# Attention by token halves, with the experts of the first half in pieces between the column products of the second

## The edit

Units are ordered by half: all four groups of half 0, then of half 1. Half 0 is complete after burst 31. Its output product is put at bursts 36 and 38, its transposition at 41 and 42, its router product at 43. From burst 44 on, a piece of the experts of half 0 follows each row tile: 14 of its 16 gate/up pairs and 6 of its 8 down products by burst 63. The Silu of these 14 is g * (tanh(g/2) + 1) / 2, with two VectorE instructions for one. Row tiles get 3 banks from row 176 on and 2 from burst 44, column tiles 2 from burst 44. The heads of a burst's column tiles are ordered so that each uses the other half of the array's rows than the row tile after it. The down weights are loaded and split earlier. The remaining pieces, and all of half 1, follow the last burst.

```diff
-ROW_BANK, COL_BANK, OUT_BANK = (0, 1, 4, 5), (2, 3, 7), 6
+OUT_BANK, SPARE_BANK = 6, 4
+ROW_BANKS = ((0, 1, 4, 5), (0, 1, 5), (0, 1))
+COL_BANKS = ((2, 3, 7), (2, 3))
...
+OUT_AT = (36, 38)
+TURN_AT = (41, 42)
+MOE_BURST = 44
+ROUTE_AT = 43
...
+GATE_ORDER = [(e, i, m) for i in range(IB) for e in range(EXPERTS) for m in range(ET)]
+HALF_GATES = EXPERTS * ET
+TAIL_GATE = HALF_GATES - ET
+def gate_banks(j):
+    return (2, 3) if j > HALF_GATES and j % 2 else (4, 5)
+def down_bank(d, tp):
+    if d < EXPERTS - 2:
+        return 7
+    return ((0, 1) if d % 2 else (7, 6))[tp]
+def first_burst_of(e):
+    return MOE_BURST + ET + 3 * (e - 1)
+def moe_pieces():
+    pieces = {MOE_BURST + m: [("gate", m, 0), ("gate", m, 1), ("up", m, 0), ("up", m, 1)] for m in range(ET)}
+    for e in range(1, EXPERTS - 1):
+        n, j, d = first_burst_of(e), ET * e, e - 1
+        pieces[n] = [("gate", j, 0), ("gate", j, 1), ("up", j, 0), ("up", j, 1)]
+        pieces[n + 1] = [("down", d, 0), ("down", d, 1), ("gate", j + 1, 0), ("gate", j + 1, 1)]
+        pieces[n + 2] = [("up", j + 1, 0), ("up", j + 1, 1), ("down", d, 2), ("down", d, 3)]
+    return pieces
...
+            def silu_of(j):
+                act.wait_ge(gate_full, j + 1)
+                if j >= 4:
+                    act.wait_ge(hmoe_lo_done, j - 3)
+                if j < TAIL_GATE:
+                    act.activation(silu[:, j % 4, :], bank[gate_banks(j)[0]][:], ACT.Tanh, scale=0.5)\
+                        .then_inc(silu_done, 1)
+                else:
+                    act.activation(silu[:, j % 4, :], bank[gate_banks(j)[0]][:], ACT.Silu).then_inc(silu_done, 1)
...
-                for hh in range(GH):
-                    column_tile(n, hh)
-                    if row < UNITS * MAX_TILES:
-                        row_tile(row)
-                        row += 1
+                for turn in range(GH):
+                    column_tile(n, turn)
+                    if turn < len(ROWS_IN[n]):
+                        row_tile(ROWS_IN[n][turn])
+                    if n in MOE_PIECES:
+                        moe_piece(*MOE_PIECES[n][turn])
...
+            def gate_part(j):
+                dve.wait_ge(silu_done, j + 1)
+                dve.scalar_tensor_tensor(out=silu[:, j % 4, :], in0=silu[:, j % 4, :], scalar=1.0,
+                                         in1=bank[gate_banks(j)[0]][:], op0=ALU.add, op1=ALU.mult)\
+                   .then_inc(gate_read, 1)
+            def up_part(j):
+                dve.wait_ge(up_full, j + 1)
+                dve.wait_ge(gate_read, j + 1)
+                dve.scalar_tensor_tensor(out=silu[:, j % 4, :], in0=silu[:, j % 4, :], scalar=0.5,
+                                         in1=bank[gate_banks(j)[1]][:], op0=ALU.mult, op1=ALU.mult)\
+                   .then_inc(hmoe_done, 1)
...
+            for n in range(ALL_BURSTS):
+                u, r = divmod(n, BURSTS)
+                rows_maxima(ROWS_IN[n][0:2])
+                e, phase = divmod(n - first_burst_of(0), 3)
+                of_expert = 1 <= e < EXPERTS - 1
+                if of_expert and phase == 2:
+                    up_part(ET * e + 1)
+                rows_maxima(ROWS_IN[n][2:])
...
+                if of_expert and phase == 0:
+                    gate_part(ET * e)
+                    up_part(ET * e)
+                if of_expert and phase == 1:
+                    weigh(e - 1, range(0, 2))
+                    gate_part(ET * e + 1)
+                if of_expert and phase == 2:
+                    weigh(e - 1, range(2, HT))
...
+            hidden(14)
+            invert_sums(UNITS - 1)
+            turn_back(UNITS - 1)
+            hidden(15)
+            residual3(2)
+            residual3(3)
+            norm_aggr(NORM_ROUTER, 1)
+            norm_apply(NORM_ROUTER, 1, x_tok, n_tok)
+            weigh(6)
+            xT_los(T_ROUTER, 1)
```

More of the change, by code:

```diff
@@ L74 @@
 EARLY_ROWS = (2, 6, 10)
 FIRST_ROWS = MAX_TILES // IB
[L77 to L83, removed]
+FIRST_LATE_ROW = 176
+OUT_AT = (36, 38)
+TURN_AT = (41, 42)
+MOE_BURST = 44
+ROUTE_AT = 43
@@ new lines, in rows_by_burst @@
+def rows_by_burst():
+    at, ranges = AHEAD, []
+    for n in range(ALL_BURSTS):
+        count = min(GH + (GH if n < CATCH_UP else 0), ALL_ROW_TILES - at)
+        ranges.append(range(at, at + count))
+        at += count
+    return ranges
+ROWS_IN = rows_by_burst()
+MOE_PIECES = moe_pieces()
+SILU_AT = {MOE_BURST: (0, 2), MOE_BURST + 1: (1, 2)}
+HI_AT = {MOE_BURST + 1: 0, MOE_BURST + 2: 1}
+LATE_HI_AT = {}
+for e in range(1, EXPERTS - 1):
+    SILU_AT[first_burst_of(e)] = (ET * e, 2)
+    SILU_AT[first_burst_of(e) + 1] = (ET * e + 1, 3)
+    HI_AT[first_burst_of(e) + 1] = ET * e
+    LATE_HI_AT[first_burst_of(e) + 2] = ET * e + 1
@@ L469, in row_bank_of @@
         def row_bank_of(n):
-            return ROW_BANK[n % len(ROW_BANK)]
+            for ring, first in zip(reversed(ROW_BANKS), (ROWS_IN[MOE_BURST].start, FIRST_LATE_ROW, 0)):
+                if n >= first:
+                    return ring[(n - first) % len(ring)]
         def load_group(eng, g, which, loaded=None, tokens=slice(0, TOKENS), halves=range(2)):
@@ L505, in build, with last_row_in, heads_of, slot_of @@
         row_before, last_in = {}, {}
-        for n in range(UNITS * MAX_TILES):
+        for n in range(ALL_ROW_TILES):
             row_before[n], last_in[row_bank_of(n)] = last_in.get(row_bank_of(n)), n
+        def last_row_in(b):
+            return max(n for n in range(ALL_ROW_TILES) if row_bank_of(n) == b)
+        def heads_of(n):
+            upper = [row_of(row)[1] // PH for row in ROWS_IN[n][0:GH]]
+            if not upper:
+                return (0, 2, 1, 3)
+            heads = {0: [0, 1], 1: [2, 3]}
+            order = [heads[1 - half].pop(0) for half in upper]
+            return tuple(order + heads[0] + heads[1])
+        def slot_of(n, hh):
+            return (n * GH + heads_of(n).index(hh)) % P_SLOTS
         col_turns = []
-        for n in range(UNITS * BURSTS):
+        for n in range(ALL_BURSTS):
             if n == 0 or n % BURSTS == BURSTS - 2 and n // BURSTS + 1 < UNITS:
@@ L805, in _, with moe_lo @@
                 lo_parts(split_d[e])
[L806 to L820, removed]
+            for u in range(3):
+                scale_outputs(pool, u)
+                for e in (2 * u + 2, 2 * u + 3):
+                    lo_parts(split_d[e])
+            def moe_lo(j):
+                of, i, m = GATE_ORDER[j]
+                at = slice(i * NB, (i + 1) * NB)
+                pool.wait_ge(hmoe_hi_done, j + 1)
+                pool.tensor_tensor(h_moe[1][:, of % 2, m, at], silu[:, j % 4, :],
+                                   h_moe[0][:, of % 2, m, at], ALU.subtract).then_inc(hmoe_lo_done, 1)
+            scale_outputs(pool, 3)
+            rstds(NORM_ROUTER, 0, 0)
+            scale_outputs(pool, 4)
+            for j in range(4):
+                moe_lo(j)
+            scale_outputs(pool, 5)
+            for j in range(4, 10):
+                moe_lo(j)
+            scale_outputs(pool, 6)
+            for j in range(10, TAIL_GATE):
+                moe_lo(j)
+            moe_lo(TAIL_GATE)
+            rstds(NORM_ROUTER, 1, 0)
+            for j in range(TAIL_GATE + 1, len(GATE_ORDER)):
+                moe_lo(j)
         @block.scalar
@@ L837, in _, with xT_his @@
             act.wait_ge(vectors_loaded, 16)
-            def xT_his(n, i):
+            def xT_his(n, i, chunks=range(KC)):
                 at = slice(i * NB, (i + 1) * NB)
-                for c in range(KC):
+                for c in chunks:
                     k = KC * i + c
@@ L1023, in _ @@
[L1023 to L1026, removed]
-            xT_his(T_ROUTER, 1)
-            for j in range(4, 6):
+                if n in TURN_AT:
+                    xT_his(T_ROUTER, 0, [TURN_AT.index(n)])
+                if n in ROUTE_EXP_AT:
+                    route_exps(0, ROUTE_EXP_AT.index(n))
+            silu_of(14)
+            out_of_unit(UNITS - 1)
+            silu_of(15)
+            hmoe_hi(14)
+            hmoe_hi(15)
@@ L1029, in _ @@
+            xT_his(T_ROUTER, 1)
+            silu_of(16)
+            hmoe_hi(16)
+            silu_of(17)
+            route_exps(1, 0)
+            hmoe_hi(17)
+            route_exps(1, 1)
+            silu_of(18)
+            for j in range(19, len(GATE_ORDER)):
                 silu_of(j)
                 hmoe_hi(j - 1)
[L1033 to L1043, removed]
+            hmoe_hi(len(GATE_ORDER) - 1)
         @block.tensor
@@ L1329, in _, with gate_or_up @@
                     maxima(0)
-            row = AHEAD
-            for n in range(UNITS * BURSTS):
-                u, r = divmod(n, BURSTS)
+            def gate_or_up(j, which, c):
+                e, i, m = GATE_ORDER[j]
+                to = bank[gate_banks(j)[which]][:]
+                w, full = ((wg, gate_full), (wu, up_full))[which]
+                if c == 0:
+                    if j == 0:
```

(95 more changed lines are left out.)

408 lines of the change are left out of this document (201 added, 207 removed).

## What the kernel has to compute

```python
x = x + L1_attn(layernorm(x))
#   q = x@Wq+bq; latent = x@Wl+bl; k = latent@Wk+bk; v = latent@Wv+bv      (16 heads of 16)
#   out = softmax(q k^T * SCALE) v;  out @ Wo + bo
x = x + L1_ffn(layernorm(x))
#   inh = sigmoid(x @ Wr / temperature)                                    (8 experts)
#   w   = exp(-|inh-c|/0.1) * in_zone, or the two best of exp(-|inh-c|/0.3); normalized
#   h   = silu(x @ Wg[e]) * (x @ Wu[e]);  e_out = h @ Wd[e];  out = sum_e w[e] * e_out
```

## The kernel as it stood

| what | us |
| --- | --- |
| time, median of 3 runs | 497.62 (496.95 to 498.49) |
| the profiled execution: its time | 498.37 |
| the profiled execution: span of its slowest core | 496.6 |
| busy in the span: TensorE, VectorE, ScalarE, GpSimd | 428.7, 346.0, 264.9, 153.0 |

### Profiler output for the unedited kernel

How to read it: one execution, slowest core, us unless ns; L and a number is a source line. 1 busy time by engine, 2 the same in 40 slices (tenths; PEclk the granted TensorE clock), 3 DMA queues, 4 the chain that set the end, 5 groups by cost and what they waited for, 6 DMA issues and landing times.

```text
span 496.6 us, 6925 instructions; the slowest of 8 cores (490.6 to 496.6 us)
## 1 busy us (share of the span) xinstructions
PE 428.7 (86%) x2588; PEld 199.1 (40%) x2588; DVE 346.0 (70%) x678; ACT 264.9 (53%) x470; POOL 153.0 (31%) x153
## 2 busy tenths in 40 slices
PE   1698699696687879988889889899889999999997
PEld 1357447274342211212222222123344665566656
DVE  5854839637785998999999999944473873444435
ACT  2665271733643116888888988897724323222240
POOL 2999439951322000020210202110032223222330
PEclk9999889978577756999999999999997999999999
DMA  7993000001001341000000000000000000000002
GB/s 207 273 268 65 1 1 1 0 1 42 1 12 35 76 98 37 24 1 24 0 24 24 1 22 1 24 2 2 1 0 1 1 0 1 0 3 1 0 1 84
DMA packets 16595, 16.92 MB, mean 34 GB/s; under 512 B 2865, under 2 KB 15026, under 8 KB 16562
## 3 DMA queue, kind: packets, MB, share of 16 engines
q1 hardware_dynamic: 16394, 16.37, 12.2%
q10 hardware_dynamic: 168, 0.11, 0.1%
HBM read 12.16 MB, written 1.05 MB: 27 GB/s over the span
## 4 chain that ended last, share of the span: by engine, by line
DVE 39%; PE 36%; ACT 7%; POOL 5%; DMA 5%; SPq 4%; issue 3%; ACTq 0%; DVEq 0%; POOLq 0%
DVE row_max L1652 26%; PE bank L1058 25%; DMA q_stack<-in_L_ffn_Wu_dram 4%; ACT r L1000 3%; SPq L561 3%; DVE r L1449 2%; PE bank L1306 2%; DVE r L1570 2%; PE bank L1294 2%; PE bank L1232 1%; PE bank L1072 1%; PE bank L1316 1%; POOL k_stack L763 1%; POOL rstd L723 1%; POOL x_tok L758 1%
## 5 line engine op out<-in xcount | busy, mean ns | idle before, releaser
L1652 DVE TENSOR_REDUCE row_max<-bank 128x1 f32<-128x512 f32 x256 | 154.5, 677 | 3.8 <-PE bank L1232 3.8
L1000 ACT ACTIVATE r<-bank 128x512 f32<-128x512 f32 x256 | 131.3, 606 | 22.2 <-PE bank L1294 22.1
L1232 PE MATMUL bank<-k_stack,q_stack 64*128 64x512 f16 x256 | 91.8, 422 | 8.2 <-DVE row_max L1652 4.8
L1294 PE MATMUL bank<-q_stack,k_stack 64*128 64x512 f16 x256 | 76.5, 390 | 13.4 <-ACT r L1000 6.6
L1306 PE MATMUL bank<-r 128*32 128x512 f32 x512 | 69.1, 612 | 2.3 <-ACT r L1000 1.3
L819 POOL TENSOR_TENSOR r<-r 128x512 f16<-128x512 f32 x32 | 37.5, 1173 | 79.8 <-ACT r L1020 79.8
L1013 ACT ACTIVATE r<-bank 128x512 f32<-128x512 f32 x32 | 19.0, 597 | 77.3 <-PE bank L1058 77.3
L1724 DVE TENSOR_TENSOR r<-r,bank 128x512 f32<-128x512 f32 x32 | 21.8, 685 | 46.5 <-PE bank L1058 45.3
L1294 PEld LDWEIGHTS bank<-q_stack,k_stack 64*128 64x128 f16 x256 | 18.2, 94 | 85.1 <-ACT r L1000 67.1
L1058 PE MATMUL bank<-xT,wg_hi 128*128 128x512 f16 x128 | 44.2, 387 | 1.0 <-DVE xT L1469 0.7
L1058 PE MATMUL bank<-xT,wu_hi 128*128 128x512 f16 x128 | 43.9, 384 | 0.0
(11 more groups left out here) (224 smaller groups left out, 708.5 us busy)
## 6 DMA issues: line engine op xcount, KB each, us to landing
k_stack<-in_L_ffn_Wg_dram SPq DMA_DIRECT2D x1, 2048.0 KB, 12.4
q_stack<-in_L_ffn_Wu_dram SPq DMA_DIRECT2D x1, 2048.0 KB, 19.7
q_stack<-r SPq DMA_DIRECT2D x18, 64.0 KB, 2.3
k_stack<-r SPq DMA_DIRECT2D x18, 64.0 KB, 2.2
x_tok<-in_L_attn_x_dram SPq DMA_DIRECT2D x4, 256.0 KB, 4.5
wd_hi<-in_L_attn_w_dram SPq DMA_DIRECT2D x1, 1024.0 KB, 10.7
wd_lo<-in_L_attn_w_dram SPq DMA_DIRECT2D x1, 1024.0 KB, 14.1
r<-in_L_ffn_Wd_dram SPq DMA_DIRECT2D x4, 256.0 KB, 2.8
```

Source lines behind the costliest of these rows:

```text
L1000: act.activation(probs[:, tile % P_SLOTS, :], col_bank((exp_done, tile + 1))[:], ACT.Exp, scale=SCALE).then_inc(exp_done, 1)
L1232: pe.matmul(bank[row_bank_of(n)][:], qs[rows, g, hh % PH, it * P:(it + 1) * P], ks[rows, g, hh % PH, jb * NB:(jb + 1) * NB], start=True, s ...
L1294: pe.matmul(col_bank((exp_done, tile + 1))[:], ks[rows, g, hh % PH, jt * P:(jt + 1) * P], qs[rows, g, hh % PH, ib * NB:(ib + 1) * NB], sta ...
L1652: dve.tensor_reduce(row_max[:, u % 2, it, hh, jb:jb + 1], bank[row_bank_of(n)][:], AX_X, ALU.max)\
```

## A guess before measuring

VectorE was taken to pace bursts with row maxima, TensorE the later ones. 53 us off the end, 49 us more in bursts 44 to 63 and 6 us in 36 to 43 gave +2 us, about 500 us, range 483 to 513.

## Timing with the edit

Run time went up by 4.8%.

The kernel after the change takes 521.53 us (520.95 to 523.75) against 497.62 us, a ratio of 1.048 (1.043 to 1.053): 24 us slower, where 500 us with a range of 483 to 513 had been forecast. The profiled execution took 520.95 us, the span of its slowest core is 519.2 us. Ratios leave out executions in a slower state, in which the cores of one die show a lower clock; times are medians of all executions, and leaving those out would move none here by more than 1 us.

The account below looks back on a forecast made before the run.

Parts of the forecast that it names:

- moving 14 gate/up pairs and 6 down products takes 53 us off the end: Behind the last burst: 20 x 2.65 us of expert products leave the end, 53 us less.
- the chain of the second half stays as it was: Behind attention: the chain of half 1 stays there, with no time gained or lost in the sum.
- a burst with pieces takes 4.6 us once the row maxima are done: Last 11 of bursts 44 to 63: column products 0.54, values 1.0, pieces 2.65 us and some loss, 4.6 us each.
- some loss at each change: Bursts with pieces: TensorE loses some time changing between column products, values and expert pieces, within the 4.6 us.
- the 0.54 us for four column products: Bursts with pieces: a burst's four column products cost TensorE 0.54 us of the 4.6 us.
- the first nine bursts with pieces take 5.5 us each: From burst 44: VectorE's four maxima (2.7 us), gate and up parts, weighing and router steps make about 5.5 us a burst.
- bursts 36 to 43 take 6 us more: Bursts 36 to 43: residuals, norm and transposition of half 0 add about 6 us of VectorE, which sets the pace.
- forecast +2 us: Whole kernel: -53 + 49 + 6 = +2 us, about 500 us.
- The way to the other side: Bursts 44 to 63: row and column products run at once, VectorE's work hides; 4.2 us a burst, 484 us in all.

## Looking back

### Why the prediction was wrong

The kernel became 24 us slower (521.53 against 497.62 us) because the 52 us of expert work that left the end came back whole in the bursts, where changes between products of different row shapes took what TensorE time there was to gain, and the early chain of the first half (output product, residual, norm, transposition) and its router steps then came on top with 12 and 7 us, 19 of the 24. The forecast was 2 us slower, 500 us: the side was right, though at 0.47 for slower and 0.43 for faster hardly called, and the size lay outside its range.

- That moving 14 gate/up pairs and 6 down products takes 53 us off the end held: the time behind the last burst fell from 140.7 to 88.4 us, 52.3 us less. That the chain of the second half stays as it was fits this number too.
- That a burst with pieces takes 4.6 us once the row maxima are done failed; it took 5.30 us. Two of its terms were too small by about 0.3 us each. The first is "some loss at each change", 0.4 us in the sum, which measured 0.73. Each turn, a column product and the piece behind it, goes from a product on 64 rows of the array to products on 128 rows and back, and a change costs TensorE about 0.1 us. With column products on all 128 rows in the last eleven bursts, so without these changes, a burst fell to 4.57 us. The second is the 0.54 us for four column products: they took that where two of them ran at once. With a piece behind each they stand alone; at the 0.22 us from one product to the next in the kernel with all 128 rows that makes 0.87 us (an estimate). So a burst came near 4.6 us only with no change at all, and that the two figures meet is luck. With the pieces issued two by two, so with four changes instead of eight and column products in twos, the kernel took 508.14 us instead of 521.53.
- The attention burst without row maxima had taken 2.5 us and the pieces of one cost 2.62 us at what they take behind the last burst; 5.30 us is more than both. So the TensorE time that was to be gained went to the changes of shape and to column products that stand alone: with all pieces put behind the last burst the kernel took 520.79 us, the same within its interval. Two by two, the same pieces between the column products took 12.7 us less than that, so the interleaving itself was not at fault.
- That the first nine bursts with pieces take 5.5 us each came out for bursts 48 to 52 (5.3 us), but by luck: it had been added up from VectorE's work, and VectorE was busy for 21.1 of the 26.5 us, while TensorE with its changes showed no idle time. It was wrong for bursts 44 to 47 (28.2 us instead of 22). The router's small steps had been counted as VectorE work among other work. In fact the gate part (VectorE's step on the gate products) stands behind them in VectorE's program, TensorE's next gate products wait for that part (2.31 us in one place), and the column products wait behind those in TensorE's program. Without the router steps of the first half these four bursts took 21.6 us and the kernel 513.58 us. About 1.5 of the 6.6 us are a lower clock: a core of the kernel after that kept its granted clock at 1.00 took 26.7 us.
- That bursts 36 to 43 take 6 us more, for VectorE's residual, norm and transposition, failed in the overlap; they took 11.9 us more. VectorE's own work grew as forecast, by 6.5 us (busy 27.6 us against 21.1 before). The other 5.4 us are time in which VectorE stands idle, of which it had 0.1 us before: the sum put nothing for waiting on TensorE, because VectorE alone was taken for the pacer. TensorE, 89% busy there before, got two output products of 1.87 us, transposes and the router product besides, and only three row tiles can wait in PSUM. By the profile 4.6 us of VectorE's idle time ended with a product of TensorE. On cores that kept the granted clock at 1.00 the stage took 31.5 instead of 33.1 us, so 1.6 us of the 11.9 go with the clock. Taking up the residual half a burst later changed nothing (521.66 us). With pieces and chain both late, where no row maxima are left, the kernel took 508.57 us, 12 us less than with the pieces alone behind the last burst. That it is the output products, transposes or router product of TensorE in particular is argued from the waits; no run left them out.
- The misses add up in the profiled executions: 8.4 us in bursts 53 to 63 (59.0 against 50.6), 5.2 us in bursts 44 to 52 (54.7 against 49.5), 5.9 us in bursts 36 to 43 (11.9 against 6). With the forecast +2 us that is 21.5 of the 22.6 us by which the spans differ; the rest lies in bursts 0 to 35 and at the end.
- The way to the other side, 484 us if row and column products run at once on opposite halves of the array, was true of the products and did not help: a turn takes the same 1.08 us with a row tile as without one, since what sets it are the piece and the two changes around it.

At 350.16 and 350.17 us the trace of the kernel after shows the starts of the column product and the row product of one turn. The Trainium skill, "TensorE: Matmul & The Clock Gate", section Why this matters for your kernels, says that products with few rows run concurrently when they lie in distinct row groups; these two starts agree.

What stays open: whether the 0.1 us at a change is the array running empty or the weight load that comes late. And with pieces and chain late the kernel still stands 9.6 us above the one before. The stages show 6.2 us of this in the last eleven bursts, where the chain now stands, and 1.2 us each in bursts 0 to 35 and 48 to 52. The first 1.2 us lie in bursts 34 and 35 (3.25 and 2.98 us against 2.69 and 2.44), just behind the place where row tiles lose one of their four banks; no run put the bank back or took these causes apart.

### What to carry to other kernels

Before filling one engine's gaps with small pieces of other work, price the seams: on TensorE count the changes between products of different row shapes (0.1 us each here) and group pieces so that few remain. Here an engine that was 89% busy beside a busy pacer had no free time for a chain that also stopped the pacer's supply: the pacer came to wait 5.4 us. Count the work of every engine in the loop, and ask how many buffers stand between them. A small step in one engine's program costs what stands behind it on all engines that wait.

### What the runs showed of the hardware

- A change between products on 64 and on 128 rows cost about 0.1 us of TensorE, in both directions: 0.32 and 0.31 us from start to start, where products of one shape follow at 0.22 us. The weight load of the new shape went out 0.31 us after the start of the last product of the old one (400.53 against 400.22 us); between products of one shape it went out 0.01 us after (408.87 against 408.86 us).
- TensorE's clock left its upper level inside attention, which it had not done in these bursts before (granted 0.90 from 284 to 317 us and 0.94 from 317 to 345 us, 1.00 before). After the 2.31 us wait that ended at 331.33 us gate products were shown at 0.61 to 0.63 us instead of 0.38, the lower of the two levels (1.2 against 2.4 GHz). Without the router steps the granted clock was 1.00 from 321 to 343 us, which are bursts 44 to 47 there. What the lower level cost shows between cores of one execution: bursts 36 to 43 took 31.5 us on a core at 1.00 and 33.1 us at 0.90, bursts 44 to 47 took 26.7 us at 1.00, 28.2 at 0.94 and 29.8 at 0.89.
- Tanh in the exp's table needed no further table load: between 183.89 and 429.32 us, over 256 exps and 14 tanhs, the trace has none. Each load that it has took 1.28 us.
